# Graph attention after five graph layers: one pass over node blocks in place of two passes over edge tiles

## Chip, cores and metric
One core of a Trainium2 chip runs the program. The metric is the device time of one execution in microseconds (us), lower is better; the time before is the median of three runs.

## What is computed
50,000 nodes of 128 float32 features, 25,000 edges (src, dst, type) sorted by dst, 200 edge types. Each layer is `x = x + layer(relu(layernorm(x)))`: a GCN of two convolutions, a layer that takes means over both edge directions, three GIN steps, and at last graph attention, which is what the change rewrites:

```python
triple = concatenate([x[src], x[dst], relation_embedding[edge_type]], axis=1)
c = triple @ W1 + b1                      # one row of 128 for each edge
b = leaky_relu(c @ w2, 0.01)              # one score for each edge
ex = exp(b - segment_max(b, dst)[dst])
alpha = ex / segment_sum(ex, dst)[dst]
out = leaky_relu(segment_sum(c * alpha[:, None], dst), 0.01)
```

The product splits into three: W1 is made of W_RS for the source, W_RD for the destination and W_RR for the relation.

## The kernel before
Nodes are worked on in 49 blocks of 1024 (a half block is 512 nodes, 128 partitions x 4), edges in 196 tiles of 128. Engines have their own instruction streams and wait for one another on semaphores. DMAs are issued by SP and ACT (direct) and by POOL (direct and indirect: a gather or scatter of 128 rows by an index column).

The program runs in stages with a barrier between them. **Setup** (lines 409 to 642): edge lists are loaded and turned; POOL clears a tile (L495) and SP writes it over the table of sums `agg` (L475), and POOL and ACT prime their queues with small DMAs (L481). Then a loop over the 196 tiles counts degrees: DVE makes four one-hot masks a tile, two on 128 columns (L628) and two on 392 (L630), and PE multiplies them in pairs (L555, L556). L621 makes the 200 rows of the relations times W_RR, plus b1, which stay on chip as `rel_rows`. **Lists** (`list_edges`, L712 to L839): for each of 98 half blocks three windows of nodes get a list of up to 128 edges each: source indices `idx_w` and places in the window `loc_w`. Its last step is a number (`late_i`, L839) that all engines load into a register; a general branch is taken where it is over zero, which these inputs don't take. **Start** (`start`, by `dense`): the first normalisation, blocks of x in, table_a out. **Graph stages** (`run_windows`, L1855 to L2276): for each half block POOL gathers three lists of 128 source rows (L1928), and PE sums them by window masks (L1953), without any row of an edge written out. **Attention** is what remains by edge tiles, in two passes:

- `score_edges` (L1455 to L1542): for each tile SP loads the dst and type ids, broadcast to 128 partitions, POOL gathers the source row and the destination row of each edge (L1463), PE turns both (L1470, L1471), DVE makes a one-hot mask of the type, PE sums four products into the row c of each edge (L1477 to L1480), ACT copies c out (L1497) and stores it to DRAM, and DVE takes its score and the maximum over the edges of the tile with the same dst (L1517 to L1542).
- `join_tops` (L1564 to L1590): maxima of a destination that spans tiles are joined by two scans.
- `attend` (L1600 to L1665), with `output` beside it (L1430, L1437): for each tile the ids and c are loaded again, DVE makes two masks and weighs c by the exponent, PE sums edges of one destination and the carry from the tile before, DVE divides, POOL scatters the rows to `agg` in DRAM (L1665); four tiles behind, blocks of `agg` are loaded, bent and added to x.

Both passes are loops over tiles with eight buffers, their order in each engine's stream written out by hand as leads.

## Time and profile before

| | us |
|---|---|
| median of 3 runs (4455.28 to 4458.55) | 4457.22 |
| the profiled execution | 4454.77 |
| its span, first to last instruction | 4453.0 |
| busy: PE, DVE, ACT, POOL | 3009.0, 2735.4, 1717.8, 2878.1 |
| mean granted TensorE clock, share of full | 0.855 |

The profile is of one execution. Busy time is that in which an engine executes; waiting, branches and the issuing of direct DMAs are not in it. POOL's time in a gather is the making of its descriptors. The clock column (PEclk) is the share of 2.4 GHz that the throttle granted to TensorE in that stretch: 0.5 is 1.2 GHz. The DMA column is the mean busy share of the core's 16 DMA engines. A float32 matmul is two instructions in the trace.

### The profile page before, as it was taken

Reading aid. Unit: us, or ns where it says so; the run is one execution under the profiler, and the core shown is the slowest. Engines: PE = TensorE matmul, PEld = TensorE weight load, DVE = VectorE, ACT = ScalarE, POOL = GpSimd, SP = SyncE. Lnnn points to the kernel's source line nnn. Section 1 sums busy time; section 2 is a strip of 40 time slices with the busy share of each in tenths; the row PEclk is TensorE's granted clock in tenths of the full one; section 3 lists DMA queues with packets and bytes.
Section 4 is the critical chain, followed back from the end, with each engine's and each line's share of the span. In section 5 each row is a group of like instructions: output and inputs, shape, how many; then the busy total and the mean of one; then the engine's idle time right before and its main releaser. Section 6 shows DMA issues by size and latency. Waiting matters only on the chain. (4 is left out here: it accounts for less than half of the span.)

```text
span 4453.0 us, 80048 instructions
## 1 busy us (share of the span) xinstructions
PE 3009.0 (68%) x19061; PEld 2546.0 (57%) x19061; DVE 2735.4 (61%) x11248; ACT 1717.8 (39%) x4413; POOL 2878.1 (65%) x2726
## 2 busy tenths in 40 slices
PE   4500777777766776667688878887898566656553
PEld 1100666566656766666577767776777455555443
DVE  7976888789993444343323323223777677768787
ACT  0077334335553545454433323332666422222221
POOL 2000777477757777777577767776777577765454
PEclk9855999988987888787799999998999899995555
DMA  6077444478883455554445545455889555547788
GB/s 252 12 237 255 145 146 152 149 225 276 276 264 108 149 161 155 153 159 150 125 150 160 165 131 159 156 160 164 286 281 287 159 130 131 131 105 226 245 256 289
DMA packets 545378, 814.82 MB, mean 183 GB/s; under 512 B 87313, under 2 KB 218545, under 8 KB 543506
## 3 DMA queue, kind: packets, MB, share of 16 engines
q1 hardware_dynamic: 375858, 567.83, 39.3%
q0 software_dynamic: 85920, 127.53, 11.9%
q10 hardware_dynamic: 83264, 115.64, 7.1%
q8 instruction: 131, 2.15, 0.2%
q14 instruction: 205, 1.68, 0.1%
HBM read 523.54 MB, written 334.80 MB: 193 GB/s over the span
## 5 line engine op out<-in xcount | busy, mean ns | idle before, releaser
L1928 POOL DMA_INDIRECT t_in_a<-table_a,idx_w x882 | 952.3, 1080 | 481.9 <-issue 273.3
L1928 POOL DMA_INDIRECT t_in_a<-table_b,idx_w x882 | 959.7, 1088 | 367.5 <-issue 361.4
L1953 PE MATMUL wide<-t_in_c,t_in_a 128*128 128x172 f32 x2940 | 557.5, 328 | 319.3 <-DMA t_in_a<-table_b,idx_w 251.9
L2061 ACT ACTIVATE feat<-wide 128x512 f32<-128x512 f32 x490 | 290.6, 593 | 1021.5 <-PE wide L1953 1020.7
L1953 PEld LDWEIGHTS wide<-t_in_c,t_in_a 128*128 128x128 f32 x2940 | 456.1, 198 | 355.8 <-DMA t_in_a<-table_b,idx_w 282.0
L2219 DVE TENSOR_TENSOR t_node_y<-wide,bias 128x512 f32<-128x512 f32 x294 | 200.9, 684 | 676.6 <-PE wide L2028 676.4
L2028 PEld LDWEIGHTS wide<-weights,feat 128*128 128x128 f32 x3920 | 525.0, 199 | 156.6 <-issue 148.7
L2028 PE MATMUL wide<-weights,feat 128*128 128x128 f32 x3920 | 536.4, 282 | 5.4 <-DVE t_node_y L2225 3.3
L2097 ACT ACTIVATE t_node_h<-t_node_y,scale 128x128 f32<-128x128 f32 x1176 | 468.4, 485 | 168.3 <-DVE scale L2270 166.7
L2238 DVE TENSOR_TENSOR t_node_y<-t_node_y,t_in_x 128x1024 f32<-128x1024 f32 x98 | 120.2, 1226 | 480.2 <-ACT t_node_y L2077 478.1
L2147 DVE TENSOR_TENSOR t_in_c<-span_w,loc_w 128x1032 f32<-128x1032 f32 x294 | 359.9, 1225 | 54.4 <-PE wide L1953 54.4
L1665 POOL DMA_INDIRECT agg<-norm,slot_s x196 | 225.5, 1150 | 211.0 <-DVE norm L1636 181.2
L1980 PE MATMUL wide<-t_in_c,t_in_a 128*128 128x172 f32 x588 | 151.0, 410 | 262.6 <-DMA t_in_a<-table_a,idx_w 262.6
L1947 PE MATMUL wide<-raw,t_in_b 128*128 128x128 f32 x2352 | 313.9, 277 | 2.9 <-issue 2.9
L2016 PE MATMUL wide<-feat,weights 128*128 128x512 f32 x588 | 311.7, 613 | 0.0
L1947 PEld LDWEIGHTS wide<-raw,t_in_b 128*128 128x128 f32 x2352 | 290.5, 194 | 6.6 <-issue 6.6
L2067 ACT ACTIVATE feat<-wide 128x512 f32<-128x512 f32 x294 | 166.3, 601 | 331.4 <-PE wide L1980 327.4
L1990 PEld LDWEIGHTS wide<-weights,feat 128*128 128x128 f32 x2352 | 291.9, 201 | 0.0
L1990 PE MATMUL wide<-weights,feat 128*128 128x128 f32 x2352 | 290.2, 282 | 0.0
L1980 PEld LDWEIGHTS wide<-t_in_c,t_in_a 128*128 128x128 f32 x588 | 122.6, 256 | 274.4 <-issue 263.3
L1644 PE MATMUL wide<-msg,same 128*128 128x129 f32 x392 | 150.9, 487 | 180.3 <-DVE from_last L1616 178.5
L2225 DVE SCALAR_TENSOR_TENSOR t_node_y<-wide,dinv,bias 128x128 f32<-128x128 f32 x784 | 215.5, 341 | 76.8 <-PE wide L2028 76.8
(298 smaller groups left out, 6292.5 us busy)
## 6 DMA issues: line engine op xcount, KB each, us to landing
t_in_b<-table_a SPq DMA_DIRECT2D x147, 512.0 KB, 5.5
t_in_b<-table_b SPq DMA_DIRECT2D x147, 512.0 KB, 5.6
xs<-t_node_y SPq DMA_DIRECT2D x147, 512.0 KB
t_in_x<-xs SPq DMA_DIRECT2D x147, 512.0 KB
table_b<-t_node_h ACTq DMA_DIRECT2D x98, 512.0 KB
table_a<-t_node_h ACTq DMA_DIRECT2D x98, 512.0 KB
t_in_x<-in_x SPq DMA_DIRECT2D x194, 256.0 KB
table_a<-t_node_h SPq DMA_DIRECT2D x49, 512.0 KB
```

The lines of the kernel that those rows point to most:

```text
L1665: pool.indirect_dma_start(out=agg, in_=norm[:, k, :], in_offset=None, bounds_check=NP - 1, oob_is_err=False, out_offset=bass.IndirectOffse ...
L1928: pool.indirect_dma_start(out=got_rows[:, n % DS, h * WIN + j, :], out_offset=None, in_=st.table, in_offset=bass.IndirectOffsetOnAxis(ap=i ...
L1947: nc.tensor.matmul(spread(to, g), blocks_of[:, k, h * HG + g, :], turn_by, start=g == 0, stop=False, is_transpose=not st.gin, skip_group_c ...
L1953: last = nc.tensor.matmul(by_g[:, :, p0:p0 + WP], got_rows[:, k, h * WIN + j, :], window[:, n % MR, h * WIN + j, :].rearrange("p (g q) -> ...
L1980: last = nc.tensor.matmul(by_g[:, :, p0:p0 + WP], rows_of_[:, h * WIN + j, :], masks_of[:, h * WIN + j, :].rearrange("p (g q) -> p g q", g ...
L1990: last = nc.tensor.matmul(spread(made_bank(q), g), spread(turned_half(q, m), g), weights[:, w, :], start=m == 0, stop=m == 2)
L2016: nc.tensor.matmul(banks[4 + q % 2][:, :], weights[:, W_G1 + blocks[q // 2][0].l, :], flat_half(q), start=True, stop=True).then_inc(mixed_ ...
L2028: last = nc.tensor.matmul(spread(made_bank(q), g), spread(f, g), weights[:, w, :], start=True, stop=True)
L2061: nc.scalar.activation(flat_half(q), sum_bank(q)[:, :], ACT.Copy).then_inc(flat.of(q), 1)
L2097: last = nc.scalar.activation(node_h[:, k, g, :], node_y[:, k, g, :], ACT.Relu, bias=scale[:, k, 1, g:g + 1], scale=scale[:, k, 0, g:g + 1])
L2147: v.tensor_tensor(window[:, n % MR], span_w[:, :, :].to_broadcast([P, 2 * WIN, WC]), loc_w[:, 2 * WIN * i:2 * WIN * (i + 1), :].to_broadca ...
L2225: last = v.scalar_tensor_tensor(out=node_y[:, k, h * HG + g, :], in0=spread(made_bank(q), g), scalar=dinv[:, at:at + 1], in1=bias[:, st.b, :],
```

## The change
Attention becomes one stage, `run_attention`, over the 98 half blocks and the same lists as the graph stages, so that a half block's edges have their destinations in that half block. POOL gathers the three lists of source rows from table_a. PE turns the own rows of the half block and the gathered rows; ACT copies both out. PE multiplies each turned list by W_RS with a 129th column W_RS w2, so that the score's part comes with the row, and the own rows by W_RD w2 spread over 128 rows. DVE adds the relation row of each edge (read from DRAM, already with its own score part) and keeps the edge rows on chip, for seven blocks; it picks the destination's part of the score out by a masked sum. Every four blocks (24 lists) the scores are turned, so that a list lies along a row, and scans give the segments' maxima and sums; the shares are turned back. Twelve half blocks behind the front, DVE builds masks weighed by the shares, PE sums the edge rows by them, ACT copies the sum, PE turns it and adds the own row times W_RD, ACT multiplies by whether the node has an edge, DVE bends and adds x, and SP stores the block. There is no `c_rows`, no scatter to `agg` and no loading of it.

The relation rows of all edges, in order of the edges, are made in the setup: a table of 256 rows of 132 columns is written to DRAM, and POOL gathers 128 rows for each of the 196 tiles, seven tiles a group into one of two buffers, waits for the group to land, and stores it. Eleven groups run beside the counting loop, 17 beside `start`. The starting edge of each list is kept on chip (`rel_first`), and SP loads it into a register before each load of a list's relation rows.

In the counting loop one of the two wide masks a tile is made by ACT with Sign, as a step instead of a one-hot; DVE takes differences of the counts behind the loop. The clearing of `agg` moves to the general branch.

```diff
+        REL_GROUPS, REL_EARLY = TILES // HS, 11
+
+        def relation_rows(pool, lo, hi):
+            rings = [t[:, :, :].rearrange("p e f -> p (e f)")[:, 0:HS * REL].rearrange("p (k f) -> p k f", k=HS)
+                     for t in (row_ids, same)]
+            got_, put_ = added[0], added[1]
+            for n in range(lo, hi):
+                ring = rings[n % 2]
+                if n >= 2:
+                    pool.wait_ge(put_.sem, put_.base + 16 * (n - 1))
+                    own_instruction(pool)
+                for k in range(HS):
+                    t = n * HS + k
+                    pool.indirect_dma_start(out=ring[:, k, :], out_offset=None, in_=rel_table,
+                                            in_offset=bass.IndirectOffsetOnAxis(ap=type_idx[:, t:t + 1], axis=0))\
+                        .then_inc(got_.sem, 16)
+                pool.wait_ge(got_.sem, got_.base + 16 * HS * (n + 1))
+                pool.dma_start(rel_edges[n * HS * P:(n + 1) * HS * P, :].rearrange("(k p) f -> p k f", k=HS), ring)\
+                    .then_inc(put_.sem, 16)
+            if hi == REL_GROUPS:
+                pool.dma_start(rel_edges[TILES * P:(TILES + 1) * P, :], ring[:, 0, :]).then_inc(put_.sem, 16)
+                pool.wait_ge(put_.sem, put_.base + 16 * (REL_GROUPS + 1))
...
-                pool.memset(zeros[:, :], 0.0).then_inc(s_set.sem, 1)
...
+                pool.wait_ge(inverse_in.sem, 1)
+                pool.dma_start(rel_table.rearrange("(c p) f -> p c f", c=2), rel_x).then_inc(added[2].sem, 16)
+                pool.wait_ge(added[2].sem, added[2].base + 16)
+                relation_rows(pool, 0, REL_EARLY)
...
+                act.wait_ge(scale_in.sem, 1)
+                with act.Fori(0, TILES // HS) as r:
+                    for k in range(HS):
+                        t = r * HS + k
+                        act.wait_ge(counted.sem, counted.after(t - HS))
+                        nc.scalar.activation(oh_c[:, k, 1, :], iota_c[:, :], ACT.Sign, bias=step_at[:, bass.ds(t, 1)])\
+                            .then_inc(root_in.sem, 1)
...
+                v.memset(rel_x[:, :, P:REL], 0.0)
+                v.tensor_copy(type_idx, col[:, T_, 0:TILES])
+                link(v.tensor_copy(rel_x[:, :, 0:P], rel_rows[:, :, :]))
+                for c in range(2):
+                    last = v.tensor_tensor_reduce(out=d_last[:, c, 0:P], in0=rel_rows[:, c, :], in1=bias[:, 6, :], scale=1.0,
+                                                  scalar=0.0, op0=ALU.mult, op1=ALU.add, accum_out=rel_x[:, c, P:P + 1])
+                last.then_inc(inverse_in.sem, 1)
+                v.tensor_scalar(step_at[:, :], node_at[:, 3, :], -1.0, 0.5, ALU.mult, ALU.add).then_inc(scale_in.sem, 1)
...
-                            last = v.tensor_scalar(oh_c[:, k, w, :], iota_c[:, :],
-                                                   node_at[:, 2 * w + 1, bass.ds(t, 1)], None, ALU.is_equal)
-                        last.then_inc(onehot.sem, 1)
+                        v.tensor_scalar(oh_c[:, k, 0, :], iota_c[:, :], node_at[:, 1, bass.ds(t, 1)], None,
+                                        ALU.is_equal).then_inc(onehot.sem, 1)
...
+        BATCH, AHEAD, KEEP = 4, 6, 7
+
+        def run_attention():
+
+            total, halves_n = STEPS, 2 * STEPS
+            late_by = 2 * AHEAD
...
+                    def load_rel(n):
+                        c_kept.wait(sp, 2 * (n - 3) + 1)
+                        for h in range(2):
+                            q = 2 * n + h
+                            for j in range(WIN):
+                                first = sp.value_load(rel_first[q:q + 1, j:j + 1], min_val=0, max_val=TILES * P)
+                                sp.dma_start(rel_in[n % 3][:, h * WIN + j, :], rel_edges[bass.ds(first, P), :])\
+                                    .then_inc(rel_got.of(q), 16)
...
+                    def turn_own(q):
+                        n, h = q // 2, q % 2
+                        if h == 0:
+                            own.wait(pe, n)
+                        own_flat.wait(pe, q - 1)
+                        for g in range(HG):
+                            last = nc.tensor.transpose(banks[0][:, g * P:g * P + P], in_b[:, n % DS, h * HG + g, :], ident[:, :])
+                        last.then_inc(own_turned.of(q), 1)
+
+                    def turn_src(q):
+                        n, h = q // 2, q % 2
+                        got.wait(pe, q)
+                        src_flat.wait(pe, q - 1)
+                        for j in range(WIN):
+                            last = nc.tensor.transpose(banks[1][:, j * P:j * P + P], got_rows[:, n % DS, h * WIN + j, :],
+                                                       ident[:, :])
+                        last.then_inc(src_turned.of(q), 1)
+
+                    def edge_products(q):
+                        src_flat.wait(pe, q)
+                        c_kept.wait(pe, q - 1)
+                        if q == 0:
+                            ready.wait(pe, 0)
+                        for j in range(WIN):
+                            last = nc.tensor.matmul(banks[2][:, j * (P + 1):(j + 1) * (P + 1)],
+                                                    turned_src[q % 2][:, j * P:j * P + P], src_w, start=True, stop=True)
+                        last.then_inc(c_made.of(q), 1)
+
+                    def dst_scores(q):
+                        n, h = q // 2, q % 2
+                        own_flat.wait(pe, q)
+                        v_used.wait(pe, q - 1)
+                        nc.tensor.matmul(banks[3][:, :], dst_w, turned_own[n % KEEP][:, half(h)], start=True, stop=True)\
+                            .then_inc(v_made.of(q), 1)
+
+                    def aggregate(r):
+                        mask.wait(pe, r)
+                        agg_flat.wait(pe, r - 1)
+                        by_g = banks[4][:, :].rearrange("p (g q) -> p g q", g=HG)
+                        for j in range(WIN):
+                            p0 = FIRST_P[j]
+                            last = nc.tensor.matmul(by_g[:, :, p0:p0 + WP], edges_of(r)[:, j, 0:P],
+                                                    weighed_mask[r % 3][:, j, :].rearrange("p (g q) -> p g q", g=HG),
+                                                    start=j == 0, stop=j == WIN - 1, skip_group_check=True)
+                        last.then_inc(agg_made.of(r), 1)
+
+                    def node_rows(r):
+                        n, h = r // 2, r % 2
+                        agg_flat.wait(pe, r)
+                        out_left.wait(pe, r - 1)
+                        for g in range(HG):
+                            to = banks[5][:, g * P:g * P + P]
+                            nc.tensor.matmul(to, turned_sum[r % 2][:, g * P:g * P + P], ident[:, :], start=g == 0, stop=False,
+                                             is_transpose=True, skip_group_check=True)
+                            last = nc.tensor.matmul(to, turned_own[n % KEEP][:, h * HALF + g * P:h * HALF + g * P + P],
+                                                    weights[:, W_RD, :], start=False, stop=g == HG - 1, skip_group_check=True)
+                        last.then_inc(out_made.of(r), 1)
...
+                    for q in range(halves_n + late_by):
+                        r = q - late_by
+                        if q < halves_n:
+                            turn_own(q)
+                            turn_src(q)
+                        if 0 <= r < halves_n:
+                            aggregate(r)
+                        if q < halves_n:
+                            edge_products(q)
+                            dst_scores(q)
+                        if 0 <= r < halves_n:
+                            node_rows(r)
+                        if q - 1 in batch_of_end:
+                            turn_scores(batch_of_end[q - 1])
+                        if q - 3 in batch_of_end:
+                            turn_shares(batch_of_end[q - 3])
...
+                    def flatten_own(q):
+                        n, h = q // 2, q % 2
+                        own_turned.wait(act, q)
+                        out_made.wait(act, 2 * (n - KEEP) + 1)
+                        nc.scalar.activation(turned_own[n % KEEP][:, half(h)], banks[0][:, :], ACT.Copy).then_inc(own_flat.of(q), 1)
+
+                    def flatten_src(q):
+                        src_turned.wait(act, q)
+                        c_made.wait(act, q - 2)
+                        nc.scalar.activation(turned_src[q % 2], banks[1][:, 0:WIN * P], ACT.Copy).then_inc(src_flat.of(q), 1)
+
+                    def flatten_sum(r):
+                        agg_made.wait(act, r)
+                        out_made.wait(act, r - 2)
+                        nc.scalar.activation(turned_sum[r % 2], banks[4][:, :], ACT.Copy).then_inc(agg_flat.of(r), 1)
+
+                    def where_edges(r):
+                        n, h = r // 2, r % 2
+                        out_made.wait(act, r)
+                        if h == 0:
+                            put.wait(act, n - DS)
+                        if r == 0:
+                            ready.wait(act, 0)
+                        for g in range(HG):
+                            at = n * G + h * HG + g
+                            last = nc.scalar.activation(node_y[:, n % DS, h * HG + g, :], banks[5][:, g * P:g * P + P], ACT.Copy,
+                                                        scale=has_in[:, at:at + 1])
+                        last.then_inc(out_left.of(r), 1)
...
+                    for q in range(halves_n + late_by):
+                        r = q - late_by
+                        if q < halves_n:
+                            flatten_own(q)
+                            flatten_src(q)
+                        if 0 <= r < halves_n:
+                            flatten_sum(r)
+                            where_edges(r)
+                        if q - 2 in batch_of_end:
+                            raise_(batch_of_end[q - 2])
...
+                    prepare()
+                    for q in range(halves_n + late_by + 1):
+                        r = q - late_by
+                        if q - 4 in batch_of_end:
+                            keep_shares(batch_of_end[q - 4])
+                        if q - 2 in batch_of_end:
+                            from_top(batch_of_end[q - 2])
+                        if q < halves_n:
+                            keep_edges(q)
+                        if q - 3 in batch_of_end:
+                            share(batch_of_end[q - 3])
+                        if 0 <= r + 1 < halves_n:
+                            weigh_masks(r + 1)
+                        if 0 <= r - 1 < halves_n:
+                            bend(r - 1)
+                        if q < halves_n:
+                            dst_parts(q)
+                        if 0 <= r - 1 < halves_n:
+                            add_x(r - 1)
+                        if q < halves_n:
+                            add_scores(q)
+                        if q in batch_of_end:
+                            leaky(batch_of_end[q])
...
+        run_stages(None, start, lambda eng: relation_rows(eng, REL_EARLY, REL_GROUPS))
+        added[0].base += 16 * TILES
+        added[1].base += 16 * (REL_GROUPS + 1)
         before, chained = [s.base for s in signals], chain.base
         with nc.If(is_general > 0):
+            clear_sums()
...
-            run_stages(score_edges(table_a))
-            join_tops()
-            run_stages(attend(), output(True))
+            run_attention()
```

## Rows read from the trace of the kernel before

**Rows 1.** Table of windows: window, length, busy of each engine, PEclk, DMA share, GB/s.
```profile
41.00:196.00 155.00, 99.90 (x391) 22.24 (x390) 154.65 (x785) 0.00 (x0) 0.00 (x0) 0.98 0.33 139
240.00:430.00 190.00, 0.00 (x0) 0.00 (x0) 144.85 (x987) 160.42 (x441) 0.95 (x1) 0.50 0.80 273
3494.40:3995.00 500.60, 313.61 (x2352) 275.95 (x2352) 361.14 (x2254) 129.50 (x392) 372.37 (x392) 0.98 0.51 129
4004.00:4453.00 449.00, 234.81 (x784) 181.20 (x784) 353.52 (x1521) 90.93 (x393) 225.47 (x196) 0.51 0.79 252
```

**Rows 2.** Waits (us, times, longest), score stage, then attention stage.
```profile
PE wide L1470 <- DMA norm<-table_a,slot_h: 202.7, 187, 24.6
...
ACT msg L1654 <- DVE small L1608: 244.7, 167, 7.1
```

**Rows 3.** Timeline of a GIN stage: start, duration in us, engine, instruction.
```profile
2702.70 1.06 PE L1947 MATMUL wide<-raw,t_in_b 128*128 128x128 f32 x8
2703.00 0.69 DVE L2219 TENSOR_TENSOR t_node_y<-wide,bias 128x512 f32<-128x512 f32 x1 [1.79 <-PE wide L2028]
...
2703.60 1.04 PE L1953 MATMUL wide<-t_in_c,t_in_a 128*128 128x172 f32 x6
2703.81 1.00 POOL L1928 DMA_INDIRECT t_in_a<-table_a,idx_w  x1 [0.30 <-issue]
...
2704.47 1.02 PE L2016 MATMUL wide<-feat,weights 128*128 128x512 f32 x2
2704.67 0.60 ACT L2061 ACTIVATE feat<-wide 128x512 f32<-128x512 f32 x1 [1.97 <-PE wide L1953]
...
2705.33 1.05 PE L2028 MATMUL wide<-weights,feat 128*128 128x128 f32 x8
```

**Rows 4.** Timeline of the mean stage, four transposes, what follows, four copies.
```profile
1703.14 0.60 PE L1966 MATMUL wide<-ident,t_in_b 128*128 128x128 f32 x4
...
1703.35 1.14 ACT L2077 ACTIVATE t_node_y<-wide,rcount 128x128 f32<-128x128 f32 x4 [2.75 <-PE wide L1990]
...
1703.58 1.04 PE L1980 MATMUL wide<-t_in_c,t_in_a 128*128 128x172 f32 x6
```

**Rows 5.** Costliest lines of the score stage: count, busy us, mean ns, idle before.
```profile
L1490 ACT ACTIVATE t_in_a<-wide 128x256 f32<-128x256 f32 x196 | 75.2, 384 | 245.9 <-PE wide L1471 239.8 <-issue 6.1
```

**Rows 6.** Timeline, the last instruction of DVE.
```profile
4447.91 1.23 DVE L1437 TENSOR_TENSOR t_node_y<-t_in_a,t_in_x 128x1024 f32<-128x1024 f32 x1
```

**Rows 7.** Costliest lines of the attention stage.
```profile
L1616 DVE TENSOR_SCALAR from_last<-row_ids,prev_last 128x128 f32<-128x128 f32 x196 | 55.7, 284 | 0.1
```

**Rows 8.** Timeline, a gather that runs into a DVE instruction.
```profile
896.76 1.22 DVE L2147 TENSOR_TENSOR t_in_c<-span_w,loc_w 128x1032 f32<-128x1032 f32 x1
896.99 1.87 POOL L1928 DMA_INDIRECT t_in_a<-table_b,idx_w  x1 [0.30 <-issue]
```

**Rows 9.** Timeline, first gathers of the score stage and their first user.
```profile
3496.73 0.96 POOL L1463 DMA_INDIRECT norm<-table_a,slot_h  x1 [0.32 <-issue]
...
3500.45 0.48 PE L1470 MATMUL wide<-ident,msg 128*128 128x128 f32 x1 [24.61 <-DMA norm<-table_a,slot_h]
```

**Rows 10.** Timeline, list stage begins and ends, start stage begins, graph stages begin.
```profile
205.42 0.13 POOL L712 IOTA list_first<- 128x3 f32 x1 [165.99 <-ACTq L708]
...
240.06 0.14 DVE L839 CAST late_i<-late 1x1 int32<-1x1 f32 x1
...
241.42 3.67 SPq L1098 DMA_DIRECT2D t_in_x<-in_x  x8
...
426.56 3.51 SPq L1863 DMA_DIRECT2D t_in_b<-table_a  x4
```

**Rows 11.** POOL's DMAs, duration ns min/median/max: direct (setup), gathers (score stage).
```profile
L481 POOL DMA_DIRECT2D primer<-in_edge_type x24: 534/563/767, 26.3 to 38.9; - x24
...
L1463 POOL DMA_INDIRECT norm<-table_a,slot_h x196: 940/944/1027, 3496.7 to 3986.0; - x196
```

More of the change, by code:

```diff
@@ L33 @@
 LAST = E - (TILES - 1) * P
+REL = P + 4
 CHUNKS = 7
@@ L184, in gnn_kernel @@
         count_of = edges[:, :, :].rearrange("p w (t o) -> p (w t) o", o=1)
+        type_idx = top[:, 1, :].bitcast(i32)
+        rel_first = score[:, 0:WIN].bitcast(i32)
+        rel_x = carry[:, :, 0:REL]
         carrier = sig("carrier")
@@ L1703, in second_conv @@
                          conv(W_A2, 1, True), behind=beside)
-        start["ends"].append(("gpsimd", prepare_zeros))
         def last_isomorphism(beside):
```

257 lines of the change are left out of this document (245 added, 12 removed).

## The prediction

> **What bounds the kernel now.** I read the busy rows first (no engine is over 68%, so no engine as such is the bound), then the stages in the table of windows, then the waits of the two stages that the change replaces. The edge scores (3494.4 to 3995) and the attention with the output beside it (4004 to 4453) take 500.6 and 449.0 us [rows 1]; with the join of the tops between them this is 4453.0 - 3494.4 = 958.6 us. In the first no engine is full: PE waits for the gathered rows 202.7 us [rows 2], two gathers a tile on POOL, 392 in all. In the second DVE is busy 353.5 of 449 us, the TensorE clock has fallen to 0.51, DMA is at 0.79, and the longest wait is ACT on a DVE instruction on one column, 244.7 us [rows 1, 2]: many short instructions a tile and a chain through all engines. All six graph stages before (426 to 3494) are left alone. The other places touched are the counting of degrees (DVE 154.65 busy in 155 us, so it is the bound there; POOL idle) and the first normalisation (240 to 430, DMA share 0.80, POOL idle) [rows 1].
>
> **The new attention stage, per half block (98 of them).** Work of q: 4 transposes of own rows, 3 of gathered rows, 3 products of 129 columns, 1 of 512. Work of r = q - 12: 3 masked sums of 172 columns, then 4 transposes and 4 products of 128. Pitches at full clock, from start to start: 4 products of 128 columns 0.90, 3 sums of 172 columns 0.87, one of 512 columns 0.86 [rows 3]; 4 transposes 0.44 [rows 4]. So PE: 0.44 + 0.33 + 0.67 + 0.86 + 0.87 + 0.44 + 0.90 = 4.5 us, 441 us for all.
> ACT: flatten own 0.60 and sums 0.60 (512 columns [rows 3]), flatten gathered 0.49 (384 columns, between 0.38 for 256 [rows 5] and 0.60), the four scaled copies 1.14 [rows 4]: 2.8 us.
> DVE: a tensor with tensor instruction on 1024 columns is 1.23 [rows 6], so 0.65 for 512; edge rows 387 columns from PSUM 0.55 (0.69 for 512 [rows 3]); three masks 0.75 (0.28 for 128 columns [rows 7]); bend and add 0.65 each; three destination parts with sum 1.2 (each between 0.28 and 0.69; I take 0.40, nearer to the mask); scores 0.16. That is 4.0, and 4.7 us a batch of scans, exponent and shares (17 short instructions) over 8 halves add 0.6: 4.6 us.
> POOL: 3 gathers at 1.30 [rows 3], 3.9 us, 382 in all; 1.87 for one that runs into a two-tensor instruction of DVE [rows 8], so up to 5.5.
> No engine alone fills more than 4.6 us, but the order ties them in a ring, as banks 0, 1, 4 and 5 have one buffer each. ACT writes the four copies of r - 1 only when PE has made them, and behind them in its queue stand the two flattenings of q, for which PE waits before the edge products; and behind these in PE's queue stand the next node rows. Once round: copies 1.14, flatten own 0.60, flatten gathered 0.49, hand-over with first weight load 0.25, edge products 0.67, destination scores 0.86, node rows 1.34, pipeline end and hand-over 0.15 = 5.5 us. DVE (4.6) fits beside it, even where a share step (2 us) stands before the masks; that costs at most some tenths in 13 halves.
> The stage: 7 us to the first rows on chip (before, 3494.4 to 3500.4 and a third gather [rows 1, 9]); 12 halves of front work at the gather rate, 47; 86 x 5.5 = 473; 12 halves of back work at 3.5 (copies 1.14, flatten 0.60, rows 1.34, hand-overs 0.4), 42; exponents on ACT 4; end 7 (before, 3.9 from the last DVE instruction [rows 6], and a bend more). Sum 580 instead of 958.6: -379. Bounds: the PE sum with fill and drain, 441 + 60 = 500, and 6.7 us a half, if the copies cost 0.40 each and hand-overs double, 690.
> DMA moves 116 MB (own, x and out 25.7 each, gathers and relation rows 19 and 20); at 0.79 the old stage moved 252 GB/s [rows 1], so some 460 us at that share: hidden below 580.
>
> **SP's queue.** Per block six register loads of a list's start, each before its DMA, and four other DMAs. The trace has one such load before the start stage: DVE ends at 240.20, SP's first DMA is at 241.42 [rows 10], with a block change in it: 1.2 us at most; POOL's own part and the issue pitch leave at least 0.3. With 0.7 and 0.45 of issue: 6 x 1.15 + 4 x 0.45 = 8.7 us against 11.0 for two halves; hidden. At 1.2 it is 11.7 and the half costs 5.85 (+30 us).
>
> **The relation rows in the setup.** 28 groups on POOL, 11 beside the counting, 17 beside the first normalisation, each: 7 gathers at 1.27 (8.6 from first start to last end), landing 2.8 (the second gather ends at 3497.69, PE starts at 3500.45 [rows 9]), one store of 896 rows, and only then the next group. The store is a direct DMA from POOL; the trace has such ones of 128 elements at 0.56 us [rows 11], so from 0.56 to 7 x 0.56 = 3.9. I take 1.5, nearer to the low end because the time of one gather hardly depends on its bytes. Group: 8.6 + 2.8 + 1.5 + 0.6 of waits = 13.5 us; 12.6 and 16 are the ends.
> Early part: the counting begins at 41 now [rows 1]; the relations' extra DVE steps (two products with sum, four copies) end at 43, their table is in DRAM and POOL told at 46.5, 11 x 13.5 = 149 end at 195. Counting itself shrinks: a tile's four masks take 0.79 us of DVE [rows 1], the three that are left 0.59 at the mean; ACT's Sign on 392 columns is 0.50 by the line from 0.38 (256) to 0.60 (512) and hides beside them; 196 x 0.59 = 116, with the nine microseconds after it DVE ends near 170. So the gain of 38 us is covered by POOL: the lists begin at 196 instead of 205.4 [rows 10], -9. The clearing of the sums (25.7 MB) goes; I cost it at nothing, as it ran beside the counting, which DVE bounds.
> Start stage: 241 to 426.4 now [rows 10], 185 us. POOL's 17 groups, with 1 us more landing each as DMA is at 0.80, are 17 x 14.5 = 247, last store and wait 4: 251, +65. DMA itself: 0.80 x 190 = 152 us of full queues, and 17 x 1792 rows; the score stage moved 5 x 196 x 128 = 125,000 rows of 512 B in 0.51 x 500.6 x 16 queue-us [rows 1], 33 ns each, 63 more: 215, below 251. Bounds +25 (DMA alone bounds) and +105.
> Nothing covers this +65 since the graph stages start only at the end of the block.
>
> **Weighing a rule.** Beside a two-tensor instruction a gather took 1.87 instead of 1.00 [rows 8]; beside the steady short instructions of the score stage it never took over 1.03, and POOL's direct DMAs beside DVE's casts 0.77 at most [rows 11]. By the Trainium skill (SBUF — State Buffer, "SBUF: two separate sides") GpSimd can't write the descriptors of its DMAs while DVE runs an instruction that uses both read ports. By that rule, were the counting loop's instructions of that kind, where DVE never rests, all 11 early groups would be held back, and the sum would be that of rival E; of its rows the trace agrees with the rule in rows 8 and not in rows 11.
>
> **Sum.** 4453.0 - 379 - 9 + 65 = 4130, and 1.8 around the span (4454.8 of the profiled run); the median of the runs lies 2.4 higher: 4134 us.
>
> **Rivals.**
> A, 45%: as above, 4134, own range 4080 to 4190.
> B, 20%: the setup's groups cost 18 us (store near or above its upper end, landings late): early end 245 (+40), start stage 310 (+125); 4130 + 165 - 56 = 4239, 4243 as a median. For: 896 scattered rows by POOL's software path, a row kind the trace lacks. Against: the constant 0.56.
> C, 12%: the ring doesn't decide, but SP's loads or DVE do at 6.4 us a half: +77, 4211.
> D, 10%: hand-overs overlap better and the setup's DMA hides; 5.0 a half (-43) and +25 instead of +65: 4051.
> E, 7%: counting starves POOL until it ends at 43 + 116 = 159, and all early groups follow: lists at 159 + 149 = 308 instead of 196, +112: 4246. Against it are [rows 11].
> F, 6%, slower: the TensorE clock. The old attention ran at 0.51 with PE busy 234.8 of 449, the counting at 0.98 with 99.9 of 155, the scores at 0.98 with 313.6 of 500.6 [rows 1]. If waits in the ring drop it to 1.2 GHz for all the stage, PE's 4.5 becomes 9.0 and PE itself decides: 98 x 9.2 + 14 = 916, -43 instead of -379; with the setup's +56 the kernel takes 4470. It decides from a granted clock of about 0.51 over the whole stage; at 0.75 the ring's PE parts (2.87 us) cost 0.96 more, 86 times, 83 us. Against: PE is busy 4.5 of 5.5 us.
> Range 4045 to 4285: D lies in it, B, C and E too; F and tails stay out. A measurement here tells 0.2%, 9 us, from no change. Faster 0.93, same 0.01, slower 0.06.
>
> **What would show it.** In the trace of after: half blocks 5.5 us apart by the 512 column product; ACT waiting on PE's node rows and PE on ACT's copy of gathered rows; clock above 0.9; POOL's seven gathers every 13 to 15 us from 46 to 195 and to the end of a start stage of 250 us; relation loads landed before DVE's edge rows. It is wrong if the waits before the edge rows end with a relation load (SP), if POOL's store is seen at 4 us or more, if gathers stand still while the counting runs, or if PE's rows double in length.

## The result and the profile after

The kernel after takes 4119.3 us (median of 4 runs, 4115.9 to 4124.0); the kernel before took 4457.9 beside it (4 runs, 4455.3 to 4463.6). The ratio is 0.924, 95% interval 0.9224 to 0.9256. The prediction said 4134, range 4045 to 4285. The profiled execution of after has a span of 4114.2 us against 4453.0, 338.8 less.

Where the time went is first read from the marks between the stages. Timeline of after: start, duration, engine, instruction; the marks are the first instruction of the lists, their last, the first load of the start stage (the first normalisation), of the graph stages, and the first gather of the attention stage.

```profile
195.19 0.13 POOL L759 IOTA list_first<- 128x3 f32 x1 [16.46 <-ACTq L755]
...
229.86 0.14 DVE L887 CAST late_i<-late 1x1 int32<-1x1 f32 x1
...
231.22 4.37 SPq L1150 DMA_DIRECT2D t_in_x<-in_x  x8
...
478.15 18.04 SPq L1927 DMA_DIRECT2D t_in_b<-table_a  x5
...
3555.04 1.00 POOL L2513 DMA_INDIRECT t_in_a<-table_a,idx_w  x1 [33.55 <-issue]
```

The first gather of the old attention, in the trace of before, stands just ahead of the one in [rows 9]:

```profile
3495.46 0.96 POOL L1463 DMA_INDIRECT msg<-table_a,slot_g  x1 [34.44 <-DVE slot_h L964]
```

Against these and [rows 10]: the lists begin 10.2 us sooner (205.42 before), the graph stages 51.6 later (426.56), so the start stage with its block change grew by 62. The graph stages, up to the first gather behind them, take 3076.9 in place of 3068.9. From that gather to the end it is 559.2 in place of 957.5. Sum: 51.6 + 8.0 - 398.4 = -338.8.

The same stretches in the table of windows of after (window, length, busy of PE, PE's weight loads, DVE, ACT, POOL, granted TensorE clock, DMA share, GB/s): counting, start stage, attention.

```profile
60.00:160.00 100.00, 73.61 (x281) 21.23 (x280) 86.01 (x421) 99.41 (x161) 64.78 (x68) 0.90 0.33 82
231.50:478.00 246.50, 0.00 (x0) 0.00 (x0) 143.02 (x980) 162.51 (x441) 129.97 (x137) 0.50 0.84 274
3555.00:4114.20 559.20, 487.77 (x3273) 401.49 (x3273) 415.86 (x1437) 252.18 (x700) 297.14 (x294) 0.97 0.66 198
```

In the counting ACT is full now and DVE is not; before, DVE was full [rows 1]. In the attention stage the TensorE clock is at 0.97 of 2.4 GHz and PE is busy 87% of the time, where the old attention had 52% at 0.51 [rows 1].

The waits of after in the steady part of the attention stage (3640 to 4060; us in all, times, longest):

```profile
ACT t_node_y L2636 <- PE wide L2574: 215.1, 80, 2.7
POOL t_in_a L2513 <- PE wide L2534: 90.6, 54, 2.6
DVE t_in_c L2680 <- PE wide L2544: 60.6, 42, 1.6
...
PE wide L2544 <- ACT feat L2620: 31.0, 69, 0.6
```

ACT waits for PE's node rows in each of the 80 halves, and PE for ACT's copy of the gathered rows in 69. No line of the list names a relation load or a gather. One turn of the ring, as the timeline has it (one of the halves with a batch's steps in it):

```profile
3810.87 1.14 ACT L2636 ACTIVATE t_node_y<-wide,degree 128x128 f32<-128x128 f32 x4 [2.73 <-PE wide L2574]
...
3812.08 0.57 ACT L2615 ACTIVATE feat<-wide 128x512 f32<-128x512 f32 x1
...
3812.56 0.46 ACT L2620 ACTIVATE feat<-wide 128x384 f32<-128x384 f32 x1
...
3813.07 0.94 PE L2544 MATMUL wide<-raw,feat 128*128 128x129 f32 x6 [0.60 <-ACT feat L2620]
3813.85 1.02 PE L2552 MATMUL wide<-feat,raw 128*128 128x512 f32 x2
...
3814.71 0.27 PE L2572 MATMUL wide<-ident,t_in_a 128*128 128x128 f32 x1
...
3816.24 1.14 ACT L2636 ACTIVATE t_node_y<-wide,degree 128x128 f32<-128x128 f32 x4 [2.74 <-PE wide L2574]
```

From copies to copies, each from start to start: copies 1.21, own rows 0.48, gathered rows 0.51, edge products 0.78, destination scores 0.86, node rows with their end 1.53, in all 5.37. A half without a batch's steps takes 5.22, with copies 1.01 and gathered rows 0.57; the mean is 5.28. The whole stage, from the prediction's mark (3554.3): 7.3 us to the first edge products, 46.2 from these to those of the 12th half, then 86 intervals from 3607.76 to 4061.17, 5.27 each, and 53.0 to the end.

The front isn't even. Windows of after up to the 12th half, and PE's waits for gathers in them:

```profile
3555.00:3578.00 23.00, 16.38 (x52) 10.90 (x52) 5.75 (x30) 3.39 (x7) 17.79 (x18) 0.51 0.62 178
3578.00:3607.70 29.70, 21.25 (x125) 14.57 (x123) 18.12 (x79) 10.26 (x20) 22.70 (x24) 1.00 0.60 166
PE wide L2534 <- DMA t_in_a<-table_a,idx_w: 2.0, 2, 1.1
```

For 23 us the TensorE clock is granted at 0.51 (1.2 GHz), with PE busy 16.4 us of them; the edge products of a half take 1.66 us, and the first four halves are 6.6, 5.4 and 5.3 us apart. At full clock the products take 0.94 us, and the halves come mostly every 3.30 us.

### The profile page after: what moved, and what is told of

Same layout as the page of the kernel before. It is cut to its first block and busy times, and to the rows that moved or that the text cites. A ratio compares the mean times of both kernels' runs of the same rounds, so it can differ in the third digit from the quotient of the medians.

```text
span 4114.2 us, 68060 instructions
## 1 busy us (share of the span) xinstructions
PE 2946.4 (72%) x19190; PEld 2492.5 (61%) x19190; DVE 2397.7 (58%) x8709; ACT 1893.5 (46%) x4552; POOL 2795.9 (68%) x2656
## 3 DMA queue, kind: packets, MB, share of 16 engines
q0 software_dynamic: 86448, 131.28, 13.5%
## 5 line engine op out<-in xcount | busy, mean ns | idle before, releaser
L1992 POOL DMA_INDIRECT t_in_a<-table_a,idx_w x882 | 950.3, 1077 | 306.0 <-issue 273.8
L2513 POOL DMA_INDIRECT t_in_a<-table_a,idx_w x294 | 297.1, 1011 | 203.7 <-issue 112.5
L2011 PE MATMUL wide<-ident,t_in_b 128*128 128x128 f32 x784 | 124.7, 284 | 258.1 <-DVE t_in_c L2211 254.7
```

The costliest lines, as they stand in the source:

```text
L1992: pool.indirect_dma_start(out=got_rows[:, n % DS, h * WIN + j, :], out_offset=None, in_=st.table, in_offset=bass.IndirectOffsetOnAxis(ap=i ...
L2011: nc.tensor.matmul(spread(to, g), blocks_of[:, k, h * HG + g, :], turn_by, start=g == 0, stop=False, is_transpose=not st.gin, skip_group_c ...
L2513: pool.indirect_dma_start(out=got_rows[:, n % DS, h * WIN + j, :], out_offset=None, in_=table_a, in_offset=bass.IndirectOffsetOnAxis(ap=id ...
```

## The experiments

Each run is given with the ratio to the kernel before on its own chip; after itself is 0.924. The kernels b, c and d ran twice and j once, h five times, the others four times. To read small differences: what no edit touched, the graph stages, took between 3072.3 and 3089.9 us in the twelve profiles (after and all kernels below), so a mark inside one profile is told from another to a few us only by a mark ahead of them. Five profiles with the same setup (after, c, b, i, a) start the graph stages at 478.2, 479.7, 481.8, 482.7 and 482.9.

**What paces the attention stage.** Theory 1: the ring of PE and ScalarE. Rivals: the gathers, SyncE's loads, VectorE.

a. ScalarE's order.

```diff
                         if q < halves_n:
                             flatten_own(q)
                             flatten_src(q)
+                        if 0 <= r - 1 < halves_n:
+                            where_edges(r - 1)
                         if 0 <= r < halves_n:
                             flatten_sum(r)
-                            where_edges(r)
+                        if r == halves_n - 1:
+                            where_edges(r)
```

> ScalarE's order in the attention stage alone is changed: the two copies of the next front half (own rows, gathered rows) now stand ahead of the four scaled copies of the node rows, not behind them. Theory 1 (a half block is paced by a ring: node rows on PE 1.3-2.0, scaled copies 1.14, own copy 0.60, gathered copy 0.49, edge products, dst scores; PE itself is busy 4.80 of 5.25 us per half): the ring opens and PE alone paces, halves 4.8 to 4.9 us apart, 86 x 0.35 to 0.45 = 30 to 38 us less, about 4085 us. Rival (GpSimd's gathers, SyncE's six relation loads per block or VectorE pace the half, and PE and ScalarE wait on them): less than 5 us change.

Measured: 4083.6 us (4081.0 to 4091.5), ratio 0.9152 (0.9134 to 0.917), 36 us below after. From the 13th to the last half it is 4.86 us a half in place of 5.28. Windows of a, steady part:

```profile
3623.00:4040.00 417.00, 404.23 (x2861) 343.58 (x2859) 356.02 (x1234) 216.33 (x607) 279.16 (x251) 1.00 0.74 224
```

PE is busy 404 of 417 us, 97%. The ring was what decided, and PE itself comes next, 0.4 us below it.

b. The destination scores made twice.

```diff
+                        nc.tensor.matmul(banks[3][:, :], dst_w, turned_own[n % KEEP][:, half(h)], start=True, stop=True)
                         nc.tensor.matmul(banks[3][:, :], dst_w, turned_own[n % KEEP][:, half(h)], start=True, stop=True)
```

> TensorE makes the dst score product of each half block (L2552, 128x512) twice, with the same result. Theory 1 (TensorE lies on the pacing ring): each of 90 halves grows by the product's pitch of 0.94 us: +80 to +85 us, about 4200 us. Rival (another engine paces and TensorE has the 0.45 us per half of slack that its busy share leaves): +0 to +44 us.

Measured: 4195.5 us (2 runs), ratio 0.9405 (0.9382 to 0.9428), 76 us above after; 6.10 us a half in the steady part against 5.28 there in after. All of the added product goes into the period, so PE lies on the ring; the 0.8 a half is near the pitch of 0.86, not the 0.94 of the expectation.

c. Fewer gathers, no registers.

```diff
-            got = Tick(gathered, [16 * WIN] * halves_n)
+            got = Tick(gathered, [16] * halves_n)
...
-                                first = sp.value_load(rel_first[q:q + 1, j:j + 1], min_val=0, max_val=TILES * P)
+                                first = min(q * 280 + j * 93, TILES * P)
...
-                        for j in range(WIN):
+                        for j in range(1):
```

> In the attention stage GpSimd gathers one list of edge rows per half in place of three, and SyncE's six relation loads per block start at constant rows in place of rows read from registers (edge features and relation rows of two windows in three are then others than the reference's). Theory 1: both queues are hidden behind the PE-ScalarE ring, so the time stays within 5 us of 4119, with GpSimd's busy time falling by about 180 us. Rival (gathers at 3.9 us per half with issue, or SyncE at 7.3 us per block, delay some of the halves; or the DMA share of 0.70 does): 15 to 38 us less, down to the 4.8 us per half that PE is busy.

Measured: 4109.0 us (2 runs), ratio 0.9211 (0.9189 to 0.9233): 10 us below after, between the 5 of the theory and the 15 of the rival. Steady halves stay at 5.27 against 5.28, with GpSimd's busy time down from 232 to 71 us in 420:

```profile
3640.00:4060.00 420.00, 383.39 (x2655) 319.54 (x2653) 328.33 (x1157) 201.90 (x566) 71.46 (x71) 1.00 0.62 192
```

The whole stage is 4.8 us shorter, all in its front: from the first gather to the 13th half's products it takes 52.4 us in place of 57.7. Gathers are a part of it at most, as PE waited 2.0 us for them there in after. The clock differs more: in c it was granted at 0.63 from 6 to 12 us behind the first gather and at 1.00 from 12 to 26, in after at 0.50 up to 22. Why it rose sooner isn't shown; in e and f, which gather all lists, it was 1.00 from 12 to 26 us too. The rest of the gain lies ahead of this stage, where nothing was changed (its graph stages took 3072.3, the least of the twelve).

i. Batches of two blocks.

```diff
-        BATCH, AHEAD, KEEP = 4, 6, 7
+        BATCH, AHEAD, KEEP = 2, 6, 7
```

> The segment scans of the attention stage run over batches of two blocks in place of four (BATCH 2), so VectorE's 4.4 us of batch work come every 4 halves in place of every 8: 0.55 us more per half on VectorE, 4.13 to 4.7 us busy. Theory 1 (ring of PE and ScalarE at 5.25 us per half): VectorE stays below the ring; only the two extra steps of PE per batch (0.3 us) come 11 times more, +3 us, 4119 to 4125. Rival (VectorE's order of work holds PE's masks or its products up at a batch): 0.5 us x 90 halves, up to +45 us.

Measured: 4130.0 us (4128.4 to 4133.5), ratio 0.9255 (0.924 to 0.927). Its attention stage takes 564.7 us from first gather to end against 559.2, +5.5, with VectorE busy 366 of 420 us against 331; a steady half is 5.33 in place of 5.28. VectorE's load hides. By medians it is 10.7 us above after, more than the 6 that were allowed; in the profiled runs, 17.6 apart, the other 12 lie ahead of this stage, where nothing was changed (graph stages 4.5 later, and 3084.4 long). The rival with its 45 us falls.

**What bounds the counting.** The prediction had POOL's groups there. The trace of after speaks against it: POOL is done at 178.7, and ACT's last mask ends at 184.6. ACT's loop, two turns of 28, each of 7 tiles:

```profile
99.50 1.28 ACT L602 ACT_TABLE_LOAD   x1
100.80 3.70 ACT L602 ACTIVATE t_in_b<-iota_c,top 128x392 bf16<-128x392 f16 x7
104.51 1.28 ACT L602 ACT_TABLE_LOAD   x1
105.81 3.70 ACT L602 ACTIVATE t_in_b<-iota_c,top 128x392 bf16<-128x392 f16 x7
```

One function is used in the loop, and still each turn loads its table: 5.01 us for 7 tiles, 0.716 a tile, where VectorE needs 0.58 for its three masks (196 tiles in 113.2 us in f). The loads are 28 x 1.28 = 36 us.

f. A loop body of 28 tiles.

```diff
-                with act.Fori(0, TILES // HS) as r:
-                    for k in range(HS):
-                        t = r * HS + k
+                with act.Fori(0, TILES // HS // 4) as r:
+                    for u in range(4 * HS):
+                        t, k = r * HS * 4 + u, u % HS
```

> ScalarE's counting loop has 28 tiles in its body in place of 7 (7 turns in place of 28), nothing else. Theory A (a table load of 1.28 us in each turn makes ScalarE the slowest of the counting loop): 21 loads less is 27 us less of ScalarE; VectorE's three masks (0.6 us per tile) or GpSimd's eleven groups (done at about 180) then set the end, the list stage starts at 180 to 184 in place of 195, 11 to 15 us less, about 4106. Theory B (GpSimd sets it already, or VectorE does): within 3 us of 4119.

Measured: 4109.6 us (4105.1 to 4119.7), ratio 0.921 (0.9191 to 0.9228), 10 us below after; the runs of the two overlap, so the marks tell more. Timeline of f:

```profile
165.08 2.60 DVE L689 RECIPROCAL dinv<-dinv 128x392 f32<-128x392 f32 x1
...
180.27 0.98 POOL L277 DMA_DIRECT2D rel_edges<-row_ids  x1 [1.98 <-DMA row_ids<-rel_table,top]
...
185.93 0.13 POOL L759 IOTA list_first<- 128x3 f32 x1 [4.68 <-ACTq L755]
```

VectorE's last work of the counting now ends at 167.7, POOL's 11th store at 181.3, and the lists begin at 185.9: here POOL is the bound, as the prediction had wanted it already for after. That it wasn't there in after, e below shows once more: POOL is done at 156.2 in it, 22 us sooner, and the lists begin at 195.5 as in after. Graph stages start at 473.4, 8 us sooner than in the mean of the five.

g. The old counting loop with the groups beside it.

```diff
-                        pe.wait_ge(root_in.sem, root_in.after(r * HS + k))
...
-                        nc.scalar.activation(oh_c[:, k, 1, :], iota_c[:, :], ACT.Sign, bias=step_at[:, bass.ds(t, 1)])\
-                            .then_inc(root_in.sem, 1)
...
+                        v.tensor_scalar(oh_c[:, k, 1, :], iota_c[:, :], node_at[:, 3, bass.ds(t, 1)], None,
+                                        ALU.is_equal).then_inc(onehot.sem, 1)
```

> The counting loop of the kernel before is put back (VectorE makes all four masks of a tile, ScalarE none); the relation groups stay on GpSimd. Theory A (in the changed kernel ScalarE with a table load in each of 28 loop turns sets the end of the count at about 180 to 190, and the list stage starts at 195.2): with four VectorE masks the list stage starts at about 205 as in the kernel before [GpSimd was done at about 180], +8 to +12 us, about 4129. Theory B (GpSimd's eleven relation groups set the start of the list stage, as the prediction had it): within 3 us of 4119. Theory C (four VectorE masks slow the relation gathers below them: gathers over 1.2 us each): lists later than 215.

Measured: 4144.7 us (4138.9 to 4155.6), ratio 0.9299 (0.9277 to 0.9321), 25 us above after. The lists begin at 214.4: 19 us later than in after (8 to 12 were expected), and 9 later than in the kernel before, whose counting loop this is. So none of the three theories has the size. Where do 9 us come from?

j. The old counting loop alone.

```diff
-        REL_GROUPS, REL_EARLY = TILES // HS, 11
+        REL_GROUPS, REL_EARLY = TILES // HS, 0
```

> As g_old_counting (four VectorE masks a tile, none on ScalarE), but all 28 relation groups come in the start stage, none beside the counting loop. Theory C (VectorE's masks and GpSimd's DMA issues slow each other where they run side by side: 292 and 335 ns for the masks of 128 and 392 columns against 245 and 312 in the kernel before, gathers up to 1.08 us against 0.95, 9 us on the start of the lists): masks are back at 245 and 312 ns and the lists start at 205 +- 1. Rival (the loop is slower for another reason, such as its place in the code or the waits): masks near 290 ns and lists at 212 or later. The start stage grows by 11 groups of about 14 us, so the whole is about 4119 + 10 + 11 x 14 = 4280 us.

Measured: 4259.4 us (one run), lists at 208.1, between the two forecasts. Mean durations of the masks can't be compared with the kernel before (their order in a tile is another, and overlapping ones count double), so the counts decide: 60 to 160 us, before, g and j.

```profile
60.00:160.00 100.00, 64.13 (x256) 14.43 (x254) 100.00 (x509) 0.00 (x0) 0.00 (x0) 1.00 0.32 136
```

```profile
60.00:160.00 100.00, 63.15 (x240) 13.79 (x240) 100.00 (x481) 0.00 (x0) 66.18 (x64) 0.97 0.31 76
```

```profile
60.00:160.00 100.00, 64.18 (x254) 14.42 (x254) 100.00 (x510) 0.00 (x0) 0.00 (x0) 1.00 0.00 0
```

VectorE never rests in any of them and makes 509, 481 and 510 instructions in 100 us: with POOL's DMAs beside it, 6% fewer. From its first mask to its last the loop takes 154.5 us before and in j, and 161.5 in g. So 7 of the 9 us are this, and 2 come ahead of the loop, which begins at 43.5 in g (44.2 in j) in place of 41.5, behind the steps that make the relation table. A DMA share of this height isn't enough to cause it: it was 0.32 before too, with none of it issued by POOL (those DMAs, which clear the sums, only read SBUF). In g the gathers beside the masks took 1.075 us in the mean into one of the two tiles and 1.008 into the other, against 0.948 in its start stage. The Trainium skill (SBUF — State Buffer, "SBUF: two separate sides") has VectorE and GpSimd share a pair of ports: where VectorE's instruction is one of a two-port mode, or reads two inputs from SBUF against a GpSimd operation that reads it too, whichever starts first holds the pair to its end while the other blocks. Losses on both sides, 6% on VectorE and up to 13% on a gather, agree with such turns; whether these masks are of that kind no run here shows.

**What bounds the start stage.** Theory D: POOL's chain of seven gathers, the wait until they have landed, and the store, 17 times. Rival: the DMA engines.

Stores of after at the stage's end:

```profile
417.43 0.98 POOL L277 DMA_DIRECT2D rel_edges<-same  x1 [4.97 <-DMA same<-rel_table,top]
431.70 0.98 POOL L277 DMA_DIRECT2D rel_edges<-row_ids  x1 [4.52 <-DMA row_ids<-rel_table,top]
443.43 0.98 POOL L277 DMA_DIRECT2D rel_edges<-same  x1 [1.97 <-DMA same<-rel_table,top]
455.03 0.98 POOL L277 DMA_DIRECT2D rel_edges<-row_ids  x1 [1.85 <-DMA row_ids<-rel_table,top]
```

While the stage's own loads and stores run (to 442) a group takes 14.6 us in the mean, with 3.8 to 6.8 of waiting for its rows; behind them 11.6 with 1.9, as beside the counting. Windows of after with the stage's own work and behind it:

```profile
231.50:442.00 210.50, 0.00 (x0) 0.00 (x0) 143.02 (x980) 162.51 (x441) 113.17 (x119) 0.50 0.93 306
442.00:478.00 36.00, 0.00 (x0) 0.00 (x0) 0.00 (x0) 0.00 (x0) 16.80 (x18) 0.50 0.31 85
```

So the DMA engines are nearly full while the stage's own work lasts, and what POOL's chain adds is the 36 us behind it, with the DMA share at 0.31.

d. One gather a group.

```diff
-                for k in range(HS):
+                for k in range(HS if n < 2 else 1):
```

> After the first two relation groups each group gathers one of its seven lists and stores all seven (the relation rows of six edge tiles in seven are then stale). The stores and their waits stay. Theory D (the start stage lasts as long as GpSimd's 17 groups one behind another, each 6.7 gathers + 4.5-5.1 landing + 1.0 store + waits): a group falls by 6 x 0.96 = 5.8 us, the start stage by 17 x 5.8 = 98 us at most, down to where its own loads and stores end, which was 442 of 470 us: the graph stages start 30 to 50 us earlier, about 4075 to 4090 us. Rival (the added DMA traffic sets the start stage: six sevenths of the gathered bytes go too, but all of the stores stay): the stage's own loads and stores end 0 to 15 us earlier than at 442 and the whole is over 4095 us.

Measured: 4072.9 us (4062.4 and 4083.3), ratio 0.9131 (0.9096 to 0.9166), 46 us below after. The graph stages start at 433.9, 44 sooner, and the stage's own stores end at 427, in place of 442. The 15 are what the rival gave to the DMA traffic at most; the other 29 are the chain.

e. The store behind the next group's gathers.

```diff
-                     for t in (row_ids, same)]
-            got_, put_ = added[0], added[1]
+                     for t in (row_ids, same, msg)]
+            got_, put_ = (added[0], added[3]), (added[1], added[4], added[5])
...
+                if n > lo:
+                    store(n - 1)
+            store(hi - 1)
```

> The same relation gathers and stores on GpSimd, but over three tiles in place of two and the store of a group issued behind the gathers of the next one, so that GpSimd no longer waits for a group's gathers to land. Theory D (GpSimd's chain of gathers, landing wait and store sets the start stage): a group falls from 11.8 to about 8.3 us in the counting part and from 14.3 to 9 or 10 us in the start stage; GpSimd is then done at about 400, and the stage ends where its own loads and stores end, 442 or a few us later for the denser traffic: graph stages start at 445 to 455 in place of 478, 23 to 33 us less, about 4090 us. Rival (DMA-bound stage: queues full, gathers slower as they come closer together): start of the graph stages within 8 us of 478.

Measured: 4090.2 us (4086.2 to 4092.8), ratio 0.9169 (0.915 to 0.9188), 29 us below after. Timeline of e, from one group's store to the next:

```profile
307.53 0.98 POOL L270 DMA_DIRECT2D rel_edges<-msg  x1
308.81 0.96 POOL L280 DMA_INDIRECT same<-rel_table,top  x1 [0.30 <-issue]
...
316.34 0.94 POOL L280 DMA_INDIRECT same<-rel_table,top  x1 [0.30 <-issue]
317.28 0.98 POOL L270 DMA_DIRECT2D rel_edges<-row_ids  x1
```

A group takes 9.75 us, early or late, and the same gathers are 0.94 to 0.96 us under load: only the wait for the rows had grown. The graph stages start at 449.1. The stage's own stores end at 442 as in after, and POOL is done at 402, up to which the DMA share is 0.98. Now the DMA engines bound the stage:

```profile
231.00:449.00 218.00, 0.00 (x0) 0.00 (x0) 143.62 (x980) 162.81 (x441) 129.90 (x137) 0.50 0.93 310
```

Theory D holds with the rival's floor close under it: 218 us at 310 GB/s, where the serial chain made 246.5 at 274.

**All together.** h: the edits of a, e and f, and 13 groups early; k: 16.

```diff
-        REL_GROUPS, REL_EARLY = TILES // HS, 11
+        REL_GROUPS, REL_EARLY = TILES // HS, 13
```

> Four edits together: ScalarE's order of the attention stage (as in a_act_order), relation groups over three tiles with the store behind the next gathers (as in e_piped), ScalarE's counting loop of 28 tiles (as in f_long_sign), and 13 of the 28 groups ahead of the lists in place of 11. If the three causes are apart from each other: early groups take 46.5 + 13 x 9.8 = 174 us, so the lists start at about 186 as in f_long_sign (-9.5); the start stage, DMA-bound once GpSimd does not wait, has 2 groups less of 0.95 MB each at 300 GB/s (-6), so the graph stages begin at 449 - 9.5 - 6 = 434 (44 us sooner than 478); the attention stage gains 36. About 4119 - 80 = 4039 us. Rival (the start stage takes the gain of the lists back, as it took half of it in f_long_sign): about 4050.

> As h_all13, with 16 groups ahead of the lists. Theory (a group costs 9.8 us of the end of the count once GpSimd is past 185 us, and 3.2 us of DMA in the start stage): GpSimd is done at 46.5 + 16 x 9.8 = 203, the lists start at 206 (+20 against h_all13), the start stage is 10 us shorter, +10 us in all, about 4049. Rival (the later groups hide entirely under the start stage's own DMA): +20 us against h_all13.

Measured: h 4036.3 us (4030.9 to 4046.8, 5 runs), ratio 0.9057 (0.9045 to 0.9069): 83 us below after, 0.980 of it, and the fastest kernel of this study. k 4057.5 us (4050.9 to 4059.4), ratio 0.909 (0.9076 to 0.9104). Timeline of h:

```profile
177.31 2.60 DVE L698 RECIPROCAL dinv<-dinv 128x392 f32<-128x392 f32 x1
...
181.45 0.13 POOL L768 IOTA list_first<- 128x3 f32 x1 [5.59 <-ACTq L764]
...
431.14 61.77 SPq L1936 DMA_DIRECT2D t_in_b<-table_a  x10
```

The three causes add: 36 + 29 + 10 is 75 of the 83. POOL is done at 176 and VectorE at 179.9, so counting is balanced at 13 groups; VectorE pays for it, since it ended at 167.7 in f. k is 21 us above h, where the theory had 10 and the rival 20. In k POOL is done at 206.1 and the lists begin at 210.5 (+29 against h, where +20 was expected: h's lists began 4.6 sooner than forecast and k's 4.5 later), and the graph stages at 453.1 (+22). Three groups less save the start stage 7 us, 2.3 each and not 3.2, so of a late group little is seen once the chain doesn't wait, though the rival's nothing is too little.

## Why the prediction was right, and where it wasn't

**Attention, -379 forecast, about -399 measured** (958.6 to 559.9, from 3554.3). Right: the ring as the bound (a, b, c, i), with its two waits as named; entry 7.3 against 7; behind the last front half 53.0 against 42 + 4 + 7. The mis-sized term is the ring's period, 5.27 against 5.5, 86 times, which is all of the 20 us. By the means of the trace (5.28), flattening the own rows took 0.48 from start to start, not 0.60, and the gathered rows with the hand-over to PE 0.56, not 0.74; the copies took 1.07, not 1.14, and the edge products 0.77, not 0.67.
The front, "12 halves of front work at the gather rate, 47", measured 46.2 by luck. The gathers didn't pace it: PE waited 2.0 us for them in all, and c with a third of them has the same 3.30 us a half. Three intervals of 5.3 to 6.6 us at half the clock made the time longer, and the next ones, mostly 3.30 in place of 3.9, made it shorter.
PE's sum of 4.5 a half was low: with the ring opened it is 4.86 in a, of which PE is busy 4.7. Nothing hung on it in the forecast; a gain beyond the ring does. The clock of rival F stood at 0.97 over the stage.

**SyncE.** Forecast 6 x 1.15 a block, hidden. Six loads with their registers took 5.9 us, 0.98 each, and c shows that they are hidden.

**Counting, -9 forecast, -10.2 measured, by another cause.** Here the step failed. "ACT's Sign on 392 columns is 0.50 ... and hides beside them" left out what a loop turn adds to it, a table load of 1.28 us each (an activation itself took 0.53), and "the gain of 38 us is covered by POOL" put the wrong engine at the end: POOL was done at 178.7, as its group mostly took 11.8 us and not 13.5 (store 0.98 against 1.5 taken, landing 1.9 against 2.8), while ACT kept the masks going to 184.6, where VectorE's were forecast to end near 160. POOL came 16 us sooner than forecast and the masks some 25 later, and the mark came out right by luck; f took the second away and the lists began at 185.9. On the table loads the Trainium skill (ScalarE activation tables: per-element evaluation and per-set limits, "Table sets in the compiler and the runtime") says that the compiler's back end places them per block of code; the trace agrees, with one load in each turn: 28 in the 28 turns of after, 7 in the 7 turns of f.
A second miss in the same place: VectorE was taken as untouched by POOL's DMAs; it lost 6% (g, j), and more where they come denser (466 instructions in 100 us in h, 514 in f, POOL busy 78 and 65).

**Start stage, +65 forecast, +62 measured.** Right in bound and size: POOL's chain of 17 groups ended last. The group was 14.6 under load against 14.5, made up otherwise (store 0.5 less, landing 1 more). DMA alone was put at 215 us; e shows 218.

**Graph stages, 0 forecast, +8.0 in the profiled run**, and 3 to 21 in the twelve profiles against the one of before. No instruction of theirs was changed. In after 4 of the 8 us lie in the last of the six stages. The cause wasn't tried and stays open. In the sum they take back a part of what attention gave beyond the forecast, which is another reason why 4119 lies near 4134.

## What to carry to other kernels

When a stage is cut into an order of work over several engines, follow one tile round the queues, in the order in which each engine has them: the longest loop back to the start was the period here, though no engine was full, and the cheapest gain left was to move one step in one queue (36 us). When work is put beside other work "to hide", price it as a chain with its waits, not by its instructions (11.8 and 14.6 us a group of which 9.75 were work), and price it on both sides. And a forecast that comes out at the right mark is not yet explained: see which engine ends last there.

## What the runs showed of the hardware

- ScalarE loaded its function's table again in each turn of the counting loop, though the loop uses one function: 1.28 us, 28 times; the turn is 5.01 us for seven activations of 392 columns (3.70).
- VectorE made 481 instructions in 100 us beside POOL's DMA issues and 510 without them (masks of 128 and 392 columns, f16 to bf16), and the gathers into one tile took 1.075 us in the mean beside them, against 0.948 in the start stage.
- A direct DMA of 896 rows of 528 bytes took POOL 0.98 us, as much as a gather of 128 rows (0.94); the landing of seven gathers was mostly seen 1.9 us behind the last one at a DMA share of 0.33, and 4.8 us behind it in the mean at 0.93.
- In the new attention stage the TensorE clock was granted at 0.51 for the first 23 us in after, with PE busy 71% of them, and at 1.00 behind them; in c the rise came within 12 us.
